# Mixing block: products regrouped into chains of 128-row and 64-row passes, and two of a step's norms applied by ScalarE

## The chip, the cores and the metric

One NeuronCore of a Trainium2 chip runs the whole kernel in one launch. The metric is the device time of that launch in microseconds (us); lower is better. Before the change it is 966.12 us, the median of three runs (963.08 to 966.35).

## What is computed

A small two-layer model on 64 samples of 48 tokens (16 image patches and 32 text tokens), 192 channels, all in float32. The part that the change touches is layer 0:

```
h  = [patches(x) + positions, txt]                      # 64 x 48 x 192
z  = layernorm(h)
u  = ln(z; ln1_w, ln1_b);  k, v = u Wk', u Wv';  r = sigmoid(u Wr')
y  = bi_wkv(decay/T, first/T, k, v)                     # two running sums over the tokens, forward and backward
z1 = z + (r * y) Wo'
w  = ln(z1; ln2_w, ln2_b)
h  = h + z1 + sigmoid(w Wr_f') * (relu(w Wk_f')^2 Wv_f')  # hidden width 768
h  = h + gelu(layernorm(h) W0' + b0) W1' + b1           # W0, W1: weights times sums of masks; hidden width 768
```

Layer 1 (quantized attention, a batch norm, and a choice of two of eight experts for each token) follows and is the same in both kernels.

## The kernel before

`mix_and_expand` does all of layer 0, and the first products of layer 1. The 64 samples go in eight groups of eight samples (384 tokens, three tiles of 128 tokens). Tokens lie on partitions for norms and for the output projections; channels lie on partitions for the other products. Each engine has its program written out by hand, and semaphores tie them together. A step `i` of the loop works on three groups at a time. TensorE (PE) does, in this order:

- `keys_values_receptance(i + 1)`: k, v and r of the next group from `hT`, into three pairs of PSUM banks;
- `embed(i + 2)`: the patches of the group after it, into the slot that k has left;
- `ffn_turn(i - 1)`: six transposes of the third norm's result;
- `attention(i)`: the projection with Wo;
- `ffn_up(i - 1)`: 192 to 768 for the second feed-forward;
- `mix_turn(i)`: six transposes of the second norm's result;
- `ffn_down(i - 1)`: 768 to 192, which waits for the gelus of ScalarE;
- `mix_up(i)`: 192 to 768, and the 192 to 192 product of the gate;
- `first_turn(i + 2)` and `mix_down(i)`.

192 channels are held as two halves of 96 partitions, so that each product over channels is two matmuls of 96 rows. Each float32 matmul shows in the trace as two instructions, called passes here. The third part of k, v and r (channels 128 to 191 of the output) is laid on partitions 0 to 63 for the first half of the samples and on 64 to 127 for the second.

VectorE (DVE) runs the loop `finish(i - 1)` (the output of the mixing feed-forward, with the third norm's moments), `prefixes(i + 1)` (the running maximum, L925), `finished(i - 1)` (applies the third norm, L890), `maxima(i + 1)` (L930 to L945), `place(i + 2)`, `mixed(i)` (adds the projection, takes the second norm's moments and applies it, L951 to L955 and L890), the two running sums (L963, L968), `first_moments(i + 2)`, `products`, `expanded(i - 1)`, `quotients`. GpSimd (POOL) forms `rs = (variance + eps)^-0.5` (L399) and some products. ScalarE (ACT) reads k, v and r out of PSUM (`keys`, L697 and L699, `values`, `receptance`), takes the exponentials (`decays`, `weights`, `shares`), then the gelus of group `i - 1`, `mix_turned(i)`, the first norm of group `i + 2` (L741), squares, the gate and the inputs of the group after it. A norm on the vector engine is one instruction per tile, `(x - mean) * rs`; the first norm is already applied by ACT, as `x * rs + nm`, with `nm = -mean * rs` from POOL.

Queues: the loads all go out from the queue of SyncE, in the order of the program, ahead of the loop.

Of the kernel before, what the change touches and what calls it, by code (L numbers as in the profile page):

```python
# [17 lines left out]
P = 128  # L18
# [156 lines left out]
def mix_and_expand(nc, straight, passed, a, sem, sb_, PS, H, ident, identb, ones, neghalf, win, wmax, SC, LAST, LA, Q, K, V,  # L175
# [5 lines left out]
    with scope:  # L181
# [19 lines left out]
        lnv = sb("lnv", [HC, 4, 2])  # L201
        wkvr = low(HC, [2, 3 * C]).rearrange("p c (w n) -> p c w n", w=3)
        wo = sb("wo", [P, 2, C])
        wkf = sb("wkf", [HC, 2, HID])
        wrf = sb("wrf", [HC, 2, C])
# [3 lines left out]
        w0 = sb("w0", [HC, 2, HID])  # L209
# [14 lines left out]
        hT = low(HC, [2, GT])  # L224
        hT2 = sb("hT2", [HC, 2, GT])
        xf = sb("xf", [HC, 2, GT])
# [27 lines left out]
        nm = sb("nm", [P, 1, NT])  # L254
# [9 lines left out]
        def slot(k):  # L264
            return PS[:, 2 * k:2 * k + 2, :]

# [29 lines left out]
        def embedding(g):  # L296
# [4 lines left out]
            "first", "second", "text0", "text1", "text2", "conv_w", "positions", "kvr_w", "mix_w", "alphas", "late", "win_in", "decfirst", "consts", "setup", "embedded",  # L301
# [5 lines left out]
        NL = 6  # L307
# [18 lines left out]
        with nc.Block() as block:  # L326
            @block.sync
            def _(sp):
                def load(dst, src, ready):
                    sp.dma_start(dst, src).then_inc(s[ready], 16)  # L330

                def patches(g):
                    load(patch(g), a["patches"][g], "second" if g == 1 else "first")
# [13 lines left out]
                load(lnv[:, :, :], a["ln"], "kvr_w")  # L347
                load(wkvr[:, :, :, :], a["w_kvr"], "kvr_w")
# [3 lines left out]
                load(cut[:, :], a["cut"], "alphas")  # L352
# [4 lines left out]
                load(wkf[:, :, :], a["Wk_f"], "mix_w")  # L357
                load(bfc[:, :], a["b_fc"], "late")
                load(bpr[:, :], a["b_proj"].to_broadcast([P, C]), "late")
                load(wrf[:, :, :], a["Wr_f"], "late")  # L360
                load(wvf[:, :, :], a["Wv_f"], "late")
                load(w0[:, :, :], a["w_fc"], "late")
# [96 lines left out]
            def _(pe):  # L459
                def turn(src, dst, turned):  # L460
                    for c in range(2):
                        for j in range(3):
                            mm = pe.transpose(dst[0:HC, c, j * P:(j + 1) * P], src[:, j, c * HC:(c + 1) * HC],
                                              ident[:, :])
                    mm.then_inc(s[turned], 1)

# [6 lines left out]

                def part(w, ps):

                    r = rows(ps)
                    for c in range(2):
                        pe.matmul(r[:, 0:GB, 0:T], wkvr[:, c, w, 0:P], hT[:, c, :], start=c == 0, stop=c == 1)  # L478
                    for half in range(2):
                        tok = slice(half * GT // 2, (half + 1) * GT // 2)  # L480
                        for c in range(2):
                            mm = pe.matmul(r[64 * half:64 * half + 64, GB:ROWS, 0:T], wkvr[:, c, w, P:C],
                                           hT[:, c, tok], start=c == 0, stop=c == 1)
                    mm.then_inc(s["kvr"], 1)
# [7 lines left out]
                def keys_values_receptance(g):  # L492
                    pe.wait_ge(s["hT"], g * 4 + 4)
                    if g >= 2:
                        pe.wait_ge(s["relu0"], (g - 1) * HCH)
                    part(0, slot(K_SLOT))
                    if g >= 2:
                        pe.wait_ge(s["gate"], g - 1)
                    part(1, slot(V_SLOT))
                    part(2, slot(R_SLOT))  # L500

                def attention(g):

                    pe.wait_ge(s["y"], g * 2 + 2)
                    if g == 0:
                        pe.wait_ge(s["mix_w"], 64)
                    for j, (Y, r0, nr) in enumerate(((YP, 0, 8), (YX, 0, 4), (YX, 4, 4))):
                        Y = Y[:, :, :]
                        up = Y[:, r0:r0 + nr, :].rearrange("p r t -> p (r t)")
                        low = Y[:, GB:ROWS, :].rearrange("p r t -> p (r t)")  # L510
                        o = slot(ATTN)[:, j // 2, (j % 2) * 256:(j % 2) * 256 + C]
                        pe.matmul(o, up, wo[:, 0, :], start=True, stop=False,
                                  skip_group_check=True)
                        if j == 0:
                            for q in (0, 64):
                                mm = pe.matmul(o[q:q + 64, :], low[q:q + 64, :], wo[q:q + 64, 1, :],
                                               start=False, stop=True, skip_group_check=True)
                        else:
                            q = 64 * (j - 1)
                            mm = pe.matmul(o, low[q:q + 64, :], wo[q:q + 64, 1, :],  # L520
                                           start=False, stop=True, skip_group_check=True)
# [6 lines left out]
                def ffn_up(g):  # L528
                    pe.wait_ge(s["xf"], g * 2 + 2)
                    if g == 0:  # L530
                        pe.wait_ge(s["w0_ready"], 3)
# [5 lines left out]
                    for m in range(HCH):  # L537
                        if g == EARLY and m == 4:
                            pe.wait_ge(s["h1"], NG)
                        for c in range(2):  # L540
                            mm = pe.matmul(slot(opened(g)[m // 2])[:, m % 2, 0:GT], w0[:, c, m * P:(m + 1) * P],  # L541
                                           xf[:, c, :], start=c == 0, stop=c == 1)
                        mm.then_inc(s["upf"], 1)
# [18 lines left out]
                def mix_up(g):  # L562
# [5 lines left out]
                    for m in range(HCH):  # L568
                        if g == END and m == 2:
                            pe.wait_ge(s["xf"], EARLY * 2 + 2)  # L570
                        for c in range(2):
                            mm = pe.matmul(slot(UP[m // 2])[:, m % 2, 0:GT], wkf[:, c, m * P:(m + 1) * P],  # L572
                                           hT2[:, c, :], start=c == 0, stop=c == 1)
                        mm.then_inc(s["up"], 1)
# [7 lines left out]
                    for j in range(3):  # L582
                        for c in range(2):
                            mm = pe.matmul(slot(GATE)[:, j // 2, (j % 2) * 256:(j % 2) * 256 + C],
                                           hT2[:, c, j * P:(j + 1) * P], wrf[:, c, :], start=c == 0, stop=c == 1)
# [59 lines left out]
                pe.wait_ge(s["kvr_w"], 32)  # L645
# [47 lines left out]
            def _(act):  # L693
# [49 lines left out]

                def first_inputs(g):
# [5 lines left out]
                def first_turned(g):  # L750
# [3 lines left out]
                    for c in range(2):  # L754
                        for j0, j1, t0, t1 in ((0, P, 0, TP), (P, GT, TP, T)):
                            act.activation(hT[:, c, :].rearrange("p (b t) -> p b t", t=T)[:, :, t0:t1],  # L756
                                           first_slot(g)[0:HC, c, j0:j1].rearrange("p (b t) -> p b t", t=t1 - t0),
                                           ACT.Identity, bias=lnv[:, 1, c:c + 1], scale=lnv[:, 0, c:c + 1]
                                           ).then_inc(s["hT"], 1)

                def mix_turned(g):
                    act.wait_ge(s["turned2"], g + 1)
                    for c in range(2):
                        act.activation(hT2[:, c, :], slot(MIX_TURN)[0:HC, c, 0:GT], ACT.Identity,  # L764
                                       bias=lnv[:, 3, c:c + 1], scale=lnv[:, 2, c:c + 1]).then_inc(s["hT2"], 1)

                def ffn_turned(g):
                    act.wait_ge(s["turned3"], g + 1)
                    for c in range(2):
                        act.activation(xf[:, c, :], slot(ffn_slot(g))[0:HC, c, 0:GT], ACT.Copy).then_inc(s["xf"], 1)  # L770
# [42 lines left out]
                act.wait_ge(s["kvr_w"], 32)  # L813
# [5 lines left out]
                for i in range(-1, END):  # L819
                    keys(i + 1)  # L820
# [1538 lines left out]
```

## Time and profile before

| | before |
|---|---|
| median of three runs | 966.12 us |
| the profiled execution | 966.58 us |
| its span, first to last instruction | 964.8 us |
| PE busy | 735.3 us (76%) |
| DVE busy | 659.0 us (68%) |
| ACT busy | 459.2 us (48%) |
| POOL busy | 270.4 us (28%) |
| mean granted TensorE clock | 0.808 of full speed |

The span is the time between the first and the last instruction; the profiled execution's own time holds 1.8 us more around it.
### The profile page before, as it was taken

The page shows a single profiled execution, that of the slowest core. Times are in us where ns is not written, and L with a number is a line of the kernel's source. Part 1 is how long each engine was busy: PE and PEld are TensorE (multiplying, and loading weights), DVE is VectorE, ACT ScalarE, POOL GpSimd, SP SyncE. Part 2 cuts the span into 40 slices and gives each one's busy share as a digit, 9 for nine tenths or more (in the row PEclk, how much of TensorE's full clock was granted, in tenths as well). Part 3 has the DMA queues.
Part 4 walks back from the last instruction along what each step waited for, and adds up shares of the span by engine and source line. Part 5 has one row for each costly group of instructions (what it writes and reads, how often), then busy time and mean ns, then how long its engine had stood idle before and what let it go on. Part 6 is the DMA issues. An engine that isn't in the chain of part 4 may idle for free. (4 is left out here: it accounts for less than half of the span.)

```text
span 964.8 us, 14474 instructions
## 1 busy us (share of the span) xinstructions
PE 735.3 (76%) x5189; PEld 572.9 (59%) x5190; DVE 659.0 (68%) x1182; ACT 459.2 (48%) x767; POOL 270.4 (28%) x224
## 2 busy tenths in 40 slices
PE   4949999999999999999646208620491699999990
PEld 3426677767768577776435107410391599999980
DVE  6899989998988993245585999788819522222225
ACT  3424555556565634344597948772530122222223
POOL 2313324150513230000001830000200366666650
PEclk8558999999999999999855555555555699999995
DMA  7200000000000000000000000000380011111117
GB/s 215 53 25 1 25 1 25 1 25 1 25 1 1 1 1 1 0 1 1 1 1 2 1 0 2 1 1 0 85 283 0 25 60 61 60 62 61 54 39 294
DMA packets 17428, 36.13 MB, mean 37 GB/s; under 512 B 4831, under 2 KB 11751, under 8 KB 17248
## 3 DMA queue, kind: packets, MB, share of 16 engines
q1 hardware_dynamic: 12096, 25.31, 8.4%
q0 software_dynamic: 5280, 10.14, 3.5%
q8 instruction: 32, 0.52, 0.2%
q14 instruction: 20, 0.16, 0.1%
HBM read 25.99 MB, written 10.13 MB: 37 GB/s over the span
## 5 line engine op out<-in xcount | busy, mean ns | idle before, releaser
L2221 ACT ACTIVATE xT<-PS 128x256 f32<-128x256 f32 x55 | 21.1, 383 | 155.9 <-PE PS L2167 155.9
L2194 PE MATMUL PS<-W,hT 128*128 x440 | 80.6, 327 | 0.0
L2270 DVE COPY yb<-PS 128x192 f32<-128x192 f32 x55 | 19.7, 357 | 88.6 <-PE PS L2194 88.6
L2150 POOL DMA_INDIRECT y_rows<-yb,rows_to x55 | 64.4, 1171 | 51.2 <-DVE yb L2270 36.1
L399 POOL TENSOR_TENSOR rs<-vp,neghalf 128x3 f32<-128x3 f32 x16 | 19.5, 1216 | 205.0 <-DVE vp L883 198.1
L2194 PEld LDWEIGHTS PS<-W,hT 128*128 128x128 f32 x440 | 70.2, 190 | 0.1
L572 PE MATMUL PS<-hT,wkf 96*128 96x384 f32 x192 | 65.9, 501 | 1.3 <-ACT hT L764 1.3
L1234 POOL TENSOR_TENSOR LA<-LA,rm 112x1152 f32<-112x1152 f32 x16 | 33.8, 2119 | 115.0 <-DVE rm L1461 115.0
L2144 POOL DMA_INDIRECT xb<-x_rows,rows_from x55 | 53.9, 981 | 40.8 <-POOLq L1821 24.4
L541 PE MATMUL PS<-xf,w 96*128 96x384 f32 x192 | 63.9, 489 | 0.0
L2180 PE MATMUL PS<-xT,Wb 128*128 128x128 f32 x440 | 59.9, 280 | 0.0
L2260 DVE COPY Wb<-W 128x768 f32 x55 | 30.9, 562 | 42.4 <-issue 25.3
L2180 PEld LDWEIGHTS PS<-xT,Wb 128*128 128x128 f32 x440 | 57.8, 197 | 0.2 <-issue 0.2
L572 PEld LDWEIGHTS PS<-hT,wkf 96*128 96x128 f32 x192 | 37.4, 197 | 26.4 <-issue 2.4
L541 PEld LDWEIGHTS PS<-xf,w 96*128 96x128 f32 x192 | 35.9, 190 | 24.7 <-issue 1.3
L592 PE MATMUL PS<-wvf,kf 128*128 128x192 f32 x288 | 48.7, 328 | 0.9 <-ACT kf L784 0.9
L553 PE MATMUL PS<-w,gl 128*128 128x192 f32 x288 | 48.1, 326 | 0.0
L478 PE MATMUL PS<-LA 96*128 96x384 f32 x96 | 45.0, 599 | 3.7 <-ACT LA L756 3.7
L1264 PE MATMUL PS<-KMX,Qi 32*48 32x96 bf16 x768 | 17.1, 274 | 40.2 <-ACT LA L1365 25.0
L592 PEld LDWEIGHTS PS<-wvf,kf 128*128 128x128 f32 x288 | 46.7, 190 | 1.7 <-ACT kf L784 1.2
L553 PEld LDWEIGHTS PS<-w,gl 128*128 128x128 f32 x288 | 46.6, 190 | 0.0
L621 PE MATMUL PS<-XT,win 96*96 96x384 f32 x128 | 43.7, 487 | 1.1 <-ACT XT L794 1.1
(353 smaller groups left out, 1806.3 us busy)
## 6 DMA issues: line engine op xcount, KB each, us to landing
yk<-y_rows SPq DMA_DIRECT2D x8, 576.0 KB, 7.4
W<-in_w SPq DMA_DIRECT2D x1, 3072.0 KB, 20.4
LA<-in_patches SPq DMA_DIRECT2D x7, 384.0 KB, 3.2
x_rows<-X SPq DMA_DIRECT2D x4, 576.0 KB, 18.8
out_dram<-H SPq DMA_DIRECT2D x4, 576.0 KB, 4.0
hc<-in_text SPq DMA_DIRECT2D x8, 192.0 KB, 2.4
W<-in_w SPq DMA_DIRECT2D x2, 768.0 KB, 9.4
W<-in_w SPq DMA_DIRECT2D x2, 512.0 KB, 13.7
```

The lines of the kernel that those rows point to most:

```text
L478: pe.matmul(r[:, 0:GB, 0:T], wkvr[:, c, w, 0:P], hT[:, c, :], start=c == 0, stop=c == 1)
L541: mm = pe.matmul(slot(opened(g)[m // 2])[:, m % 2, 0:GT], w0[:, c, m * P:(m + 1) * P], xf[:, c, :], start=c == 0, stop=c == 1)
L553: mm = pe.matmul(slot(CLOSE)[:, j // 2, (j % 2) * 256:(j % 2) * 256 + C], gl[:, m, j * P:(j + 1) * P], w1[:, m, :], start=m == 0 and j != ...
L572: mm = pe.matmul(slot(UP[m // 2])[:, m % 2, 0:GT], wkf[:, c, m * P:(m + 1) * P], hT2[:, c, :], start=c == 0, stop=c == 1)
L592: mm = pe.matmul(slot(DOWN)[:, j // 2, (j % 2) * 256:(j % 2) * 256 + C], kf[:, m, j * P:(j + 1) * P], wvf[:, m, :], start=m == 0 and j != ...
L621: mm = pe.matmul(slot(QK_SLOTS[k])[0:HC, h, 0:GT], win[:, c, m * HC:(m + 1) * HC], XT[:, c, g * GT:(g + 1) * GT], start=c == 0, stop=c == 1)
L1234: gp.tensor_tensor(out=rows(n), in0=rows(n), in1=bcast(rm[0:PP, n % 4, :], T, 2), op=ALU.subtract).then_inc(s["less"], 1)
L2144: gp.indirect_dma_start(xb[:, b % NX, :], None, x_src, bass.IndirectOffsetOnAxis(blocks["from"][:, b:b + 1], 0)).then_inc(s["x%d" % (b % N ...
L2150: gp.indirect_dma_start(Y_rows, bass.IndirectOffsetOnAxis(blocks["to"][:, b:b + 1], 0), yb[:, b % 2, :], None, bounds_check=2 * B * T - 1, ...
L2180: pe.matmul(out(k), Wb[:, par, k * P:(k + 1) * P], xT[:, par, 1 - half, :], start=m == 0, stop=False, skip_group_check=True)
L2194: mm = pe.matmul(PS[:, 6 + par, 0:C], hT[:, par, m * P:(m + 1) * P], W2[:, bass.ds(e * 4 + m, 1), :].rearrange("p a n -> p (a n)"), start= ...
L2260: v.tensor_copy(Wb[:, par, :], W1[:, bass.ds(e, 1), :].rearrange("p a n -> p (a n)")).then_inc(s["weights"], 1)
```

## The change

Three things are changed in `mix_and_expand`.

**Products.** The 192 channels are laid as 128 and 64 rows and no longer as 96 and 96. Of two neighbouring output tiles (`m` even and odd) the even one has its first 128 channels in the full pass and the last 64 in a pass on partitions 64 to 127; the odd one has channels 64 to 191 in the full pass and channels 0 to 63 in a pass on partitions 0 to 63. For that the transposes turn 128 columns that overlap (0 to 127 and 64 to 191), so that `x[:, 0]` and `x[:, 1]` hold both. The 64-row passes of a chain thus lie on alternating halves of the array. They are put together: three full products, then the three 64-row ones. `keys_values_receptance` does k, v and r together: three full products of their first 128 outputs, their three 64-row ones, then the same for the last 64 outputs; the semaphore for k is raised in the last of these chains. The waits that stood between k and v stand ahead of all now.

**Norms.** DVE no longer applies the second and third norm of a step. It forms `nm = -mean * rs` (three numbers per partition), and ACT applies `x * rs + nm`: the third norm between `keys` and `values`, the second after `shares` and ahead of the gelus. In the last group both stay on DVE.

**Loads.** Weights and vectors arrive in more pieces: `w_kvr` in 6 (was 1), `ln` in 4 (was 1) with five copies on DVE, `Wk_f` and `w_fc` in 6 each (was 1), `Wr_f` in 4 (was 1), `cut` in 2 (was 1).

```diff
                 def turn(src, dst, turned):
                     for c in range(2):
                         for j in range(3):
-                            mm = pe.transpose(dst[0:HC, c, j * P:(j + 1) * P], src[:, j, c * HC:(c + 1) * HC],
-                                              ident[:, :])
+                            mm = pe.transpose(dst[:, c, j * P:(j + 1) * P], src[:, j, c * 64:c * 64 + P], ident[:, :])
                     mm.then_inc(s[turned], 1)
+
+                def third(bank, w, x, k, done):
+
+                    for m in range(3 * k, 3 * k + 3):
+                        pe.matmul(bank(m), w[:, m * P:(m + 1) * P], x[:, m % 2, :],
+                                  start=True, stop=False, skip_group_check=True)
+                    for m in range(3 * k, 3 * k + 3):
+                        r = rest(m % 2)
+                        pe.matmul(bank(m), w[r, HID + m // 2 * P:HID + (m // 2 + 1) * P], x[r, 1 - m % 2, :],
+                                  start=False, stop=True, skip_group_check=True).then_inc(s[done], 1)
...
-                    part(0, slot(K_SLOT))
-                    if g >= 2:
                         pe.wait_ge(s["gate"], g - 1)
-                    part(1, slot(V_SLOT))
-                    part(2, slot(R_SLOT))
...
+                    for w in range(3):
+                        pe.matmul(up(w), wkvr[:, w, 0:P], hT[:, w % 2, :], start=True, stop=False, skip_group_check=True)
+                    for w in range(3):
+                        r = rest(w % 2)
+                        pe.matmul(up(w), wkvr[r, 3 + w // 2, 0:P], hT[r, 1 - w % 2, :],
+                                  start=False, stop=True, skip_group_check=True)
+                    for w in range(3):
+                        for half in range(2):
+                            pe.matmul(low(w, half), wkvr[:, w, P:C], hT[:, w % 2, tokens(half)],
+                                      start=True, stop=False, skip_group_check=True)
+                    for w in range(3):
+                        r = rest(w % 2)
...
+                        mm.then_inc(s["kvr"], 1)
...
-                        if g == END and m == 2:
-                            pe.wait_ge(s["xf"], EARLY * 2 + 2)
...
+                    if g == END:
+                        pe.wait_ge(s["xf"], EARLY * 2 + 2)
+                    for k in range(2):
+                        third(lambda m: slot(UP[m // 2])[:, m % 2, 0:GT], wkf, hT2, k, "up")
...
+                def middle_norms(g):
+                    act.wait_ge(s["nm2"], g + 1)
+                    if g:
+                        act.wait_ge(s["turned3"], g)
+                    for j in range(3):
+                        t = g * 3 + j
+                        act.activation(hx[:, j, :], x1[:, j, :], ACT.Identity, scale=rs[:, MIXED, t:t + 1],
+                                       bias=nm[:, MIXED, t:t + 1]).then_inc(s["norm2"], 1)
...
                 for i in range(-1, END):
                     keys(i + 1)
+                    if 1 <= i:
+                        forward_norms(i - 1)
                     values(i + 1)
...
                         shares(i + 1)
+                    if 0 <= i:
+                        middle_norms(i)
                     if 1 <= i:
                         gelus(i - 1)
...
+                def shifts(n, g, rstd, ready):
+
+                    r = three(g)
+                    v.wait_ge(s[rstd], g + 1)
+                    v.scalar_tensor_tensor(nm[:, n, r], mean[:, n, r, 0], -1.0, rs[:, n, r], ALU.mult, ALU.mult
+                                           ).then_inc(s[ready], 1)
...
                     if 1 <= i:
                         finish(i - 1)
+                        shifts(FFN, i - 1, "rstd3", "nm3")
                     prefixes(i + 1)
-                    if 1 <= i:
-                        finished(i - 1)
                     maxima(i + 1)
```

On PE, at the head of a step of the loop (`LA` is the memory that holds `hT` and the weights of k, v and r; `ident,hx` are transposes), before:

```order
L478 MATMUL PS<-LA 128x8x48 x2
L482 MATMUL PS<-LA 64x4x48 x4
L478 MATMUL PS<-LA 128x8x48 x2
L482 MATMUL PS<-LA 64x4x48 x4
L478 MATMUL PS<-LA 128x8x48 x2
L482 MATMUL PS<-LA 64x4x48 x4
L470 MATMUL PS<-cw,LA 128x192 x6
L463 MATMUL PS<-ident,hx 96x128 x6
```

and now:

```order
L540 MATMUL PS<-LA 128x8x48 x3
L543 MATMUL PS<-LA 128x8x48 x3
L547 MATMUL PS<-LA 64x4x48 x6
L552 MATMUL PS<-LA 64x4x48 x6
L514 MATMUL PS<-cw,LA 128x192 x6
L498 MATMUL PS<-ident,hx 128x128 x6
```

Before, k was complete after the first two rows, v after four, r after six; now all three complete in the fourth row.

On ACT, in the same step (a `waits` names the semaphores that the row waits for; `hT` in the last row is the copy `hT2`), before:

```order
L697 ACTIVATE LA<-PS 128x12x48 [waits p1_kvr,p1_d2,p1_mm]
L699 ACTIVATE LA<-PS 128x12x48
L697 ACTIVATE LA<-PS 128x12x48 [waits p1_kvr,p1_y]
L699 ACTIVATE LA<-PS 128x12x48
L715 ACTIVATE LA<-PS 128x576 [waits p1_kvr]
L770 ACTIVATE xf<-PS 96x384 [waits p1_turned3]
...
L733 ACTIVATE LA<-LA 128x1728 [waits p1_mm]
L775 ACT_TABLE_LOAD
L775 ACTIVATE gl<-PS,bfc 128x384 [waits p1_upf] x6
L764 ACTIVATE hT<-PS,lnv 96x384 [waits p1_turned2]
```

and now:

```order
L751 ACTIVATE LA<-PS 128x12x48 [waits p1_kvr,p1_d2,p1_mm]
L753 ACTIVATE LA<-PS 128x12x48
L812 ACTIVATE hx<-H,nm,rs 128x192 [waits p1_turned2,p1_nm3]
L812 ACTIVATE hx<-H,nm,rs 128x192 x2
L751 ACTIVATE LA<-PS 128x12x48 [waits p1_kvr,p1_y]
...
L787 ACTIVATE LA<-LA 128x1728 [waits p1_mm]
L804 ACTIVATE hx<-x,nm,rs 128x192 [waits p1_turned3,p1_nm2]
L804 ACTIVATE hx<-x,nm,rs 128x192 x2
L846 ACT_TABLE_LOAD
L846 ACTIVATE gl<-PS,bfc 128x384 [waits p1_upf] x6
L835 ACTIVATE hT<-PS,lnv 128x384 [waits p1_turned2]
```

Three norms stand between `keys` and `values`, and three more ahead of the gelus' table load, so the table load and all six gelus come behind the second norm.

## Rows read from the trace of the kernel before

**Rows 1.** Timeline of PE in one step: start us, us, line, tile, shape, count.
```profile
183.24 1.46 PE L478 MATMUL PS<-LA 96*128 96x384 f32 x4
184.63 0.88 PE L482 MATMUL PS<-LA 96*64 96x192 f32 x8
185.44 1.56 PE L478 MATMUL PS<-LA 96*128 96x384 f32 x4
...
190.03 2.22 PE L470 MATMUL PS<-cw,LA 128*128 128x192 f32 x12
...
192.73 0.49 PE L512 MATMUL PS<-wo,YP 128*128 128x192 f32 x2
...
194.67 0.59 PE L512 MATMUL PS<-wo,YX 128*128 128x192 f32 x2
...
195.71 8.01 PE L541 MATMUL PS<-xf,w 96*128 96x384 f32 x24
203.76 0.86 PE L463 MATMUL PS<-ident,hx 128*96 128x128 f32 x6
204.46 6.01 PE L553 MATMUL PS<-w,gl 128*128 128x192 f32 x36
210.31 7.91 PE L572 MATMUL PS<-hT,wkf 96*128 96x384 f32 x24
218.05 2.11 PE L584 MATMUL PS<-wrf,hT 96*128 96x192 f32 x12
...
226.62 1.46 PE L478 MATMUL PS<-LA 96*128 96x384 f32 x4
```

**Rows 2.** Timeline of the other engines in the same step; brackets: idle before, releaser.
```profile
185.64 0.65 ACT L697 ACTIVATE LA<-PS 128x576 f32<-128x576 f32 x1 [3.10 <-PE PS L482]
...
186.87 2.61 DVE L925 TENSOR_TENSOR_SCAN LA<-LA 128x1176 f32<-128x1176 f32 x1 [0.41 <-ACT LA L699]
...
190.24 1.38 DVE L930 TENSOR_TENSOR LA<-LA 128x1176 f32<-128x1176 f32 x1
...
199.18 1.28 ACT L775 ACT_TABLE_LOAD   x1
...
200.47 2.57 ACT L775 ACTIVATE gl<-PS,bfc 128x384 f32<-128x384 f32 x5
...
200.88 2.82 DVE L890 TENSOR_SCALAR hx<-x,mean,rs 128x192 f32<-128x192 f32 x3
...
215.47 1.42 ACT L741 ACTIVATE hn<-hc,nm,rs 128x192 f32<-128x192 f32 x3 [9.58 <-POOL nm L413]
```

**Rows 3.** Timeline of PE in the expert stage: 64-row passes, and the next row.
```profile
800.93 0.72 PE L2185 MATMUL PS<-xT,Wb 64*128 64x128 f32 x8
801.58 0.33 PE L2166 MATMUL PS<-ident,xb 128*128 128x128 f32 x1
```

**Rows 4.** Timeline of PE: start of the first of six like steps, and their end.
```profile
94.66 1.46 PE L478 MATMUL PS<-LA 96*128 96x384 f32 x4
...
355.62 0.49 PE L512 MATMUL PS<-wo,YP 128*128 128x192 f32 x2
```

**Rows 5.** Timeline ahead of the loop, all engines, the first group.
```profile
21.31 2.90 PE L478 MATMUL PS<-LA 96*128 96x384 f32 x4 [1.95 <-ACT LA L756]
...
25.81 0.65 ACT L697 ACTIVATE LA<-PS 128x576 f32<-128x576 f32 x1 [0.70 <-PE PS L482]
...
27.10 2.61 DVE L925 TENSOR_TENSOR_SCAN LA<-LA 128x1176 f32<-128x1176 f32 x1 [3.14 <-ACT LA L699]
```

**Rows 6.** Busy time by window: length, PE, PEld, DVE, ACT, POOL, PE clock, DMA share, GB/s.
```profile
54.00:56.00 2.00, 0.23 (x1) 0.24 (x2) 1.97 (x5) 0.26 (x1) 0.00 (x0) 0.97 0.00 0
56.00:58.00 2.00, 2.00 (x8) 0.99 (x7) 2.00 (x1) 1.48 (x3) 0.00 (x0) 0.50 0.00 0
...
78.00:80.00 2.00, 2.00 (x5) 1.16 (x4) 1.97 (x6) 0.00 (x0) 1.76 (x2) 0.56 0.00 0
```

**Rows 7.** Timeline of PE: the first long run of matmuls after a wait.
```profile
74.63 6.67 PE L572 MATMUL PS<-hT,wkf 96*128 96x384 f32 x12 [1.32 <-ACT hT L764]
```

More of the change, by code:

```diff
@@ L253, in mix_and_expand @@
         rs0 = sb("rs0", [P, NT])
-        nm = sb("nm", [P, 1, NT])
+        nm = sb("nm", [P, 3, NT])
         nm0 = sb("nm0", [P, NT])
@@ L472, in embed @@
                     mm.then_inc(s["embedded"], 1)
[L474 to L484, printed above, removed]
                 def first_turn(g):
@@ L495, in keys_values_receptance, with up, low, tokens @@
                         pe.wait_ge(s["relu0"], (g - 1) * HCH)
-                    part(0, slot(K_SLOT))
-                    if g >= 2:
                         pe.wait_ge(s["gate"], g - 1)
-                    part(1, slot(V_SLOT))
-                    part(2, slot(R_SLOT))
+                    def up(w):
+                        return rows(slot((K_SLOT, V_SLOT, R_SLOT)[w]))[:, 0:GB, 0:T]
+                    def low(w, half):
+                        return rows(slot((K_SLOT, V_SLOT, R_SLOT)[w]))[64 * half:64 * half + 64, GB:ROWS, 0:T]
+                    def tokens(half):
+                        return slice(half * GT // 2, (half + 1) * GT // 2)
+                    for w in range(3):
[10 more added lines that the diff above has]
+                        r = rest(w % 2)
+                        for half in range(2):
+                            mm = pe.matmul(low(w, half), wkvr[r, 3 + w // 2, P:C], hT[r, 1 - w % 2, tokens(half)],
+                                           start=False, stop=True, skip_group_check=True)
+                        mm.then_inc(s["kvr"], 1)
                 def attention(g):
@@ L536, in ffn_up @@
                         pe.wait_ge(s["gate"], NG)
-                    for m in range(HCH):
-                        if g == EARLY and m == 4:
+                    for k in range(2):
+                        if g == EARLY and k == 1:
                             pe.wait_ge(s["h1"], NG)
[L540 to L543, printed above, removed]
+                        third(lambda m: slot(opened(g)[m // 2])[:, m % 2, 0:GT], w0, xf, k, "upf")
                 def ffn_down(g):
@@ L567, in mix_up @@
                         pe.wait_ge(s["qk_in"], 4)
-                    for m in range(HCH):
-                        if g == END and m == 2:
-                            pe.wait_ge(s["xf"], EARLY * 2 + 2)
[L571 to L574, printed above, removed]
+                    if g == END:
+                        pe.wait_ge(s["xf"], EARLY * 2 + 2)
+                    for k in range(2):
+                        third(lambda m: slot(UP[m // 2])[:, m % 2, 0:GT], wkf, hT2, k, "up")
                     if g == 0:
@@ L581, in mix_up @@
                         pe.wait_ge(s["h2"], g)
[L582 to L585, printed above, removed]
+                    turns = ((0, 0), (2, 1), (1, 0))
+                    for j, odd in turns:
+                        pe.matmul(slot(GATE)[:, j // 2, (j % 2) * 256:(j % 2) * 256 + C],
+                                  hT2[:, odd, j * P:(j + 1) * P], wrf[:, odd, :], start=j != 1, stop=False,
+                                  skip_group_check=True)
+                    for j, odd in turns:
+                        r = rest(odd)
+                        mm = pe.matmul(slot(GATE)[:, j // 2, (j % 2) * 256:(j % 2) * 256 + C],
+                                       hT2[r, 1 - odd, j * P:(j + 1) * P], wrf[r, 1 - odd, :], start=False, stop=True,
+                                       skip_group_check=True)
                     mm.then_inc(s["gatemm"], 1)
```

134 lines of the change are left out of this document (89 added, 45 removed), and 2 rows, old and new, of the table s.

## The prediction

> **What bounds the kernel now.** I read the table of busy time first, then the timeline of PE over one step of the loop, then those of the other engines over the same step. In the timeline of PE every group starts where the one before it ends: from 183.24 to the same place of the next step at 226.62 the step takes 43.38 us, and the only gap is before the turn of the second norm [rows 1]. That gap is small: `ffn_up` begins at 195.71, its 24 passes take 7.74 us as the 24 of `mix_up` do (210.31 to 218.05), so it is done at 203.45, and the turn starts at 203.76, 0.3 us later [rows 1]. It waits for DVE, whose second norm begins at 200.88 and takes 2.82 us [rows 2]. So PE sets the step, and right behind it, with 0.3 us to spare, runs a chain from k to the second norm. Both have to be costed: less work on PE is worth only what that chain allows.
>
> The chain: ACT starts to read k at 185.64, which is 2.40 us into the step; DVE's running maximum starts 1.23 us later, at 186.87; `maxima` starts at 190.24; then come the sums and the moments of `mixed`, POOL's power, and the norm at 200.88 [rows 2]. The turn is 20.52 us into the step and `ffn_down` 21.22; from there to the end of the step 22.16 us of PE follow without a wait [rows 1].
>
> **What a pass and a change of shape cost.** 36 passes of 192 columns take 5.85 us (204.46 to 210.31), 0.163 each; 24 of 384 columns take 7.74, 0.323 each [rows 1]. In `attention` four passes that change shape twice take 1.04 us (194.67 to 195.71) where four alone would be 0.65: 0.19 us for a change [rows 1]. The eight 64-column passes take 0.81 us (184.63 to 185.44); less one change that is 0.62, or four times 0.16: they run two at a time [rows 1]. Row halves do the same in the expert stage: eight 64-row passes of 128 columns take 0.65 us, less one change 0.46, which is four times 0.109 (two thirds of 0.163) [rows 3]. So three 64-row products (six passes) on halves that alternate need four pass times: one half has two products, the other one.
>
> **PE's work, part by part.**
> - `mix_up` and `ffn_up`: twice (6 + 4) x 0.323 + 2 x 0.19 = 7.22 for 7.74, so -0.52 each, -1.04 a step.
> - k, v and r: 10 x 0.323 + 10 x 0.163 + 4 x 0.19 = 5.62, for 6.79 (183.24 to 190.03) [rows 1]: -1.17.
> - `attention`: 6 x 0.163, twice 2 x 0.163, 3 x 0.19: 2.20 for 2.98 (192.73 to 195.71) [rows 1]: -0.78.
> - the gate: 10 x 0.163 + 0.38 = 2.01 for 1.96: +0.05.
>
> Together -2.94 us a step. Transposes of 128 columns for 96 move as many columns of `ident`: nothing. If halves did not overlap, each chain of three would take 0.65 us more with 384 columns; if changes of shape were free, k, v and r would take 4.86.
>
> The Trainium skill ("TensorEngine Tiling (Array Packing)", Theoretical Speedup) gives up to 2x for a contraction of at most 64. By it alone the six passes would cost three pass times, and a step would save some 1 us more on PE. The rows show the two at a time but also the 0.19 for each change, so I go by the rows.
>
> **The chain, part by part.** k is now complete only in the fourth chain: 6 x 0.323, 4 x 0.323, 6 x 0.163, 2 x 0.163 and three changes are 5.11 us; ACT started 0.20 after k's last group (185.44, 185.64) [rows 1, 2], so it starts 5.31 us into the step for 2.40: **+2.91**. PE feels it at once: `embed` needs the slot of k, free at 5.31 + 1.23 = 6.54, while its own products are done at 5.62, a wait of 0.9 us. DVE's running maximum waits too. After it the third norm is gone from DVE: the scan ends at 189.48 and `maxima` began at 190.24 [rows 2], so **-0.73** with a small wait kept. The third norm on ACT (1.42 for three, as the first norm [rows 2]) ends 8.0 us into the step, when PE has just come through `embed`: no wait. The second norm took 2.88 from 200.88 to the turn at 203.76; now it is a DVE instruction on three numbers (0.17), a handover and 1.42 on ACT, 1.69 in all: **-1.19**. Net +0.99: the turn starts 21.5 us into the step. PE, faster, gets there at 9.25 + 2.20 + 7.22 = 18.7 (9.25 is 6.55 and the 2.70 from 190.03 to 192.73 [rows 1]). It now waits 2.8 us.
>
> What is queued behind the norm on ACT is worse. The table load (1.28 from 199.18) and the gelus (0.51 apart, 2.57 for five) [rows 2] ran while DVE applied the norm. Now they come behind it: norms end at 21.42, load 1.29, two gelus 1.09: 23.8, and `ffn_down` needs two of them. It starts at 23.9 for 21.22, so PE waits another 1.7 us after its transposes. From there the old 22.16 less 0.52 plus 0.05: **45.57 us a step, +2.19**. What DVE gains is idle time; it is through with the second norm at 20.0 where it was at 20.46, so the first norm of group `i + 2` and the squares behind it are not late.
>
> **The sum with the clock as it is.** Six steps run from 94.66 to 355.62 [rows 4]; the first two took 44.29 (94.66 to 183.24 [rows 1, 4]), so 2 x 1.28 + 4 x 2.19 = +11.3. Ahead of them, at the lower clock, passes take twice as long (2.90 us for four, 1.46 in the loop), k came 4.5 us after the start (21.31 to 25.81), and DVE waited for it (3.14 us before 27.10) [rows 1, 5]. With 2 x 2.91 less the handovers that is +5.4 on a chain that DVE carries through; the second norm gives back 2.65 on DVE: +2.8. The many small loads lengthen the queue ahead of k's weights, but PE waited there for ACT's copy of the first norm (1.95 us before 21.31), not for a load [rows 5]: I take 0, bounds 0 and 1. Behind the loop three products and the last projection save 0.78 + 3 x 0.52 = 2.3, of which a wait for `xf` that was ahead of the third product of the last `mix_up` and is now ahead of all takes some back: -1.1. Sum +13.0.
>
> **The clock.** From about 18.7 to 23.9 us into each step PE now does six transposes (0.70) and waits 4.5 us. The trace has a like place: between 54 and 56 us PE was busy 0.23 us, and the granted clock, at the upper level until then (0.97 over that window), was 0.50 from there on [rows 6]. It rose again about 5.1 us after a long run of matmuls began at 74.63 (mean 0.56 in 78 to 80, so at 79.76) [rows 6, 7]. The step of before has no such gap [rows 1]. So I expect a fall in most steps: at the dearest 5.1 us at the lower level, 2.6 us lost, at the cheapest nothing; I take 1.5, since the fall can come with part of the time already waited away. Six steps: **+9** (0 to 15).
>
> The Trainium skill ("TensorE: Matmul & The Clock Gate", HAM oscillation) says that waits between bursts of matmuls bring the clock down anew each time. By it the dearer case holds; without it the sum is the cheaper one.
>
> 966.6 (the profiled execution, 0.5 above the median of 966.1) + 13.0 + 9 = 988.6; against the median **988 us**. A difference under 0.5% is about what a measurement of this kernel can't tell from none.
>
> **Rivals.**
> 1. *The chain grows, the clock stays.* 966.1 + 13 = 979. For it: the gaps are split by transposes, and each part is under 3 us. Against: the fall in [rows 6].
> 2. *Faster: PE stays the bound.* If k came no more than 0.7 us later, or the gelus did not stand behind the norm, `ffn_down` would start before 21.7 and the step would be under 43.4. With PE alone, 43.4 - 2.9 + 0.9 = 41.4: six steps -12 or more, the end -2.3, the start +2.8: 954. For it: PE is the bound now, and DVE loses 3.2 us a step (0.73 + 2.82 less two shifts). By the 2x of the Trainium skill ("TensorEngine Tiling (Array Packing)", Theoretical Speedup) it would be some 6 us less again. Against: the order on PE and ACT, which puts both behind.
> 3. *No change.* A chain shorter than I count by 2 us a step, with no fall of the clock: 966. Each part has a row, so I give it little.
> 4. *Worse.* The clock also falls around the wait for k's slot, k, v and r run at the lower level and k is later by up to 5 us: 1,000 to 1,015.
>
> **How the numbers follow.** Clock falls (979 to 999): 0.55, at 988. Rival 1 (973 to 984): 0.22. Rival 2: 0.10. Rival 3: 0.05. Rival 4: 0.08. The range leaves out rivals 2 and 4 and most of 3: 973 to 1000. Faster 0.10, same 0.05, slower 0.85.
>
> **What would show it.** In the changed kernel's steady steps: 45.5 us or more from one start of k to the next; ACT's first read of k 5.3 us in; `mix_turn` at 21.5 behind ACT's norm; `ffn_down` at 23.9 behind a gelu; a chain of three 384-column remainders in 1.3 us and two changes; a granted clock below 1.0 in windows behind `ffn_down`'s start. I am wrong if the turn starts before 20 us into the step, if the gelus' table load runs before the norm, or if PE has no gap of over 1 us there.

## The result and the profile after

The changed kernel takes 1004.11 us (median of 4 runs, 1003.04 to 1005.07) for 966.04 before: ratio 1.0401, 95% interval 1.0378 to 1.0424. It is slower, as forecast, but by 38 us where 22 were forecast, and outside the range of 973 to 1000.

The page of the changed kernel, its first lines (busy us, share of the span, instructions):

```profile
span 1001.2 us, 14522 instructions
## 1 busy us (share of the span) xinstructions
PE 714.7 (71%) x5189; PEld 555.5 (55%) x5190; DVE 654.1 (65%) x1165; ACT 474.0 (47%) x806; POOL 269.2 (27%) x224
```

PE is busy 20.6 us less, though part of its time is now spent at the lower clock, and the span is 36.4 us longer: what has grown is waiting. The timeline of PE in the step that answers to [rows 1]:

```profile
196.62 2.10 PE L540 MATMUL PS<-LA 128*128 128x384 f32 x6
198.65 1.55 PE L543 MATMUL PS<-LA 64*128 64x384 f32 x6
200.13 1.20 PE L547 MATMUL PS<-LA 128*64 128x192 f32 x12
201.26 0.87 PE L552 MATMUL PS<-LA 64*64 64x192 f32 x12
203.18 2.22 PE L514 MATMUL PS<-cw,LA 128*128 128x192 f32 x12 [1.05 <-ACT LA L753]
...
207.95 2.20 PE L504 MATMUL PS<-xf,w 128*128 128x384 f32 x6
...
220.11 1.54 PE L498 MATMUL PS<-ident,hx 128*128 128x128 f32 x6 [4.85 <-ACT hx L804]
222.47 8.68 PE L604 MATMUL PS<-w,gl 128*128 128x192 f32 x36 [0.82 <-ACT gl L846]
230.98 2.10 PE L504 MATMUL PS<-hT,wkf 128*128 128x384 f32 x6
...
246.70 1.78 PE L540 MATMUL PS<-LA 128*128 128x384 f32 x5
```

The step takes 50.08 us (246.70 less 196.62) for 43.38. The products are as cheap as forecast: k, v and r are through in 5.5 us, `ffn_up` (six, six, six and six passes from 207.95) by about 215.2. Then PE stands still for 4.85 us ahead of the turn of the second norm, which starts 23.49 us into the step, and for 0.82 ahead of `ffn_down`, at 25.85. Its 36 passes take 8.51 us (222.47 to 230.98) for 5.85 [rows 1]. The other engines in the same step (it answers to [rows 2]):

```profile
201.93 0.65 ACT L751 ACTIVATE LA<-PS 128x576 f32<-128x576 f32 x1 [7.94 <-PE PS L552]
203.15 2.61 DVE L1007 TENSOR_TENSOR_SCAN LA<-LA 128x1176 f32<-128x1176 f32 x1 [2.19 <-ACT LA L753]
205.80 1.38 DVE L1012 TENSOR_TENSOR LA<-LA 128x1176 f32<-128x1176 f32 x1
...
216.31 2.26 POOL L460 TENSOR_TENSOR LA<-LA 128x1176 f32<-128x1176 f32 x1
216.37 2.22 DVE L995 SCALAR_TENSOR_TENSOR nm<-mean,rs 128x3 f32<-128x3 f32 x1
218.52 2.60 DVE L1048 TENSOR_TENSOR_SCAN LA<-LA 128x1176 f32<-128x1176 f32 x1
218.63 1.42 ACT L804 ACTIVATE hx<-x,nm,rs 128x192 f32<-128x192 f32 x3 [4.50 <-DVE nm L995]
220.07 1.28 ACT L846 ACT_TABLE_LOAD   x1
221.37 2.94 ACT L846 ACTIVATE gl<-PS,bfc 128x384 f32<-128x384 f32 x6
```

ACT reads k 5.31 us into the step, as forecast. The surprise is L995: DVE's instruction on three numbers takes 2.22 us. The same line takes 0.17 for the third norm, at 200.80 in this step. At 216.37 it starts 0.06 us behind POOL's product for the running sums (L460, 2.26 us) and ends with it.

Busy time by window in the same step, in the columns of [rows 6]:

```profile
214.00:216.00 2.00, 1.26 (x6) 0.38 (x3) 1.93 (x8) 0.13 (x1) 0.95 (x1) 1.00 0.00 0
216.00:218.00 2.00, 0.00 (x0) 0.00 (x0) 1.93 (x2) 0.00 (x0) 2.00 (x2) 0.87 0.63 192
218.00:220.00 2.00, 0.00 (x0) 0.00 (x0) 2.00 (x2) 1.37 (x3) 0.57 (x1) 0.50 0.26 103
...
226.00:228.00 2.00, 2.00 (x9) 2.00 (x8) 2.00 (x6) 0.00 (x0) 1.78 (x2) 0.57 0.00 0
228.00:230.00 2.00, 2.00 (x14) 2.00 (x13) 1.97 (x4) 0.00 (x0) 1.92 (x3) 1.00 0.00 0
```

The granted clock, 1.00 at 214 to 216, goes to the lower level during the wait and comes back at about 227.7, well into `ffn_down`. It does so once in each of the first five steps, and twice in the sixth (below). Grouped by line over the loop, `ffn_down` after (216 passes, busy us, mean ns):

```profile
L604 PE MATMUL PS<-w,gl 128*128 128x192 f32 x216 | 48.9, 400 | 5.0 <-ACT gl L846 5.0
```

and before:

```profile
L553 PE MATMUL PS<-w,gl 128*128 128x192 f32 x216 | 36.1, 326 | 0.0
```

12.8 us in six steps, 2.1 a step.

### The profile page after: what moved, and what is told of

It reads as the page before. It is cut to its first block and busy times, and to the rows that moved or that the text cites. A ratio compares the mean times of both kernels' runs of the same rounds, so it can differ in the third digit from the quotient of the medians.

```text
span 1001.2 us, 14522 instructions
## 1 busy us (share of the span) xinstructions
PE 714.7 (71%) x5189; PEld 555.5 (55%) x5190; DVE 654.1 (65%) x1165; ACT 474.0 (47%) x806; POOL 269.2 (27%) x224
## 5 line engine op out<-in xcount | busy, mean ns | idle before, releaser
L434 POOL TENSOR_TENSOR rs<-vp,neghalf 128x3 f32<-128x3 f32 x16 | 17.2, 1072 | 246.5 <-DVE vp L958 246.5
L604 PE MATMUL PS<-w,gl 128*128 128x192 f32 x288 | 60.9, 381 | 5.0 <-ACT gl L846 5.0
L604 PEld LDWEIGHTS PS<-w,gl 128*128 128x128 f32 x288 | 58.8, 230 | 7.4 <-ACT gl L846 6.1
L498 PE MATMUL PS<-ident,hx 128*128 128x128 f32 x96 | 18.6, 347 | 42.9 <-ACT hx L804 40.6
L498 PEld LDWEIGHTS PS<-ident,hx 128*128 128x128 f32 x96 | 14.4, 177 | 48.6 <-ACT hx L804 44.9
L985 DVE SCALAR_TENSOR_TENSOR gate<-gate,PS 128x576 f32<-128x576 f32 x8 | 6.0, 753 | 54.1 <-PE PS L646 54.0
L751 ACT ACTIVATE LA<-PS 128x576 f32<-128x576 f32 x16 | 10.3, 647 | 64.1 <-PE PS L552 52.9
L2278 PE MATMUL PS<-xT,Wb 64*128 64x128 f32 x440 | 39.9, 300 | 0.0
```

Source lines behind the costliest of these rows:

```text
L498: mm = pe.transpose(dst[:, c, j * P:(j + 1) * P], src[:, j, c * 64:c * 64 + P], ident[:, :])
L604: mm = pe.matmul(slot(CLOSE)[:, j // 2, (j % 2) * 256:(j % 2) * 256 + C], gl[:, m, j * P:(j + 1) * P], w1[:, m, :], start=m == 0 and j != ...
L2278: mm = pe.matmul(out(2 * half + m), Wb[r, par, ID + m * P:ID + (m + 1) * P], xT[r, par, half, :], start=False, stop=True, skip_group_check ...
```

## The experiments

Two theories stood against each other for the loss that the forecast lacked. One: POOL's product and DVE's three-number instruction exclude each other, and PE's wait grows by those 2 us. The other: the wait is as long as it is because k comes late, or because the clock falls, and the 2.22 is only how the profile shows an instruction that was going to wait anyway. Times "before" are those of the kernel before on the same chip in the same set, 966.7 to 966.9 us.

**1. POOL's product waits until DVE has formed the shift.** The changed kernel with one wait:

```diff
                         gp.wait_ge(s["v_in"], g * 2 + 2)
+                        if 0 <= i < END:
+                            gp.wait_ge(s["nm2"], i + 1)
                         gp.tensor_tensor(out=flat(EV[:, :, :]), in0=flat(E2[:, :, :]), in1=flat(VV[:, :, :]),
```

> POOL's product for the running sum (the one that ran beside DVE's three-number instruction of the second norm) waits until that instruction is done. Theory, contention: the instruction of 2.22 us falls to about 0.2, the turn of the second norm starts 21.5 us into a step for 23.5, and a step of 49.5 us becomes 47.4: 1004 less 12 gives 992, and some us less if the shorter wait lets the clock stay up more often (985). Rival, the instruction is slow by itself: it stays at 2.2, the time stays at 1004.

Measured: 993.54 us, ratio 1.0277 (1.0250 to 1.0304). DVE and POOL in a like step, a timeline:

```profile
216.49 0.16 DVE L997 SCALAR_TENSOR_TENSOR nm<-mean,rs 128x3 f32<-128x3 f32 x1
216.56 2.61 DVE L1050 TENSOR_TENSOR_SCAN LA<-LA 128x1176 f32<-128x1176 f32 x1
...
216.82 4.41 POOL L462 TENSOR_TENSOR LA<-LA 128x1176 f32<-128x1176 f32 x1 [0.36 <-DVE nm L997]
...
221.19 1.30 POOL L468 TENSOR_TENSOR LA<-LA 128x576 f32<-128x576 f32 x1
221.26 3.70 DVE L1055 TENSOR_TENSOR_SCAN LA<-LA 128x1176 f32<-128x1176 f32 x1 [2.09 <-POOL LA L462]
```

The instruction is back at 0.16, the turn starts at 21.43 us into the step and `ffn_down` at 23.79: the 21.5 and 23.9 of the prediction. The collision has moved, though: now POOL's product starts 0.26 us behind DVE's scan and takes 4.41 us, that is, to the scan's end (219.17) and then its own 2.1. So the theory of exclusion holds, both ways round. The six steps take 284.7 us for 296.4, 11.7 less; but ahead of the loop the same wait costs time, and the loop starts at 100.11 for 97.41. The clock still falls: `ffn_down` is busy 49.6 us in six steps for 48.9.

**2. The norms alone.** The kernel before, with ACT's norms and DVE's shifts as in the diff, and the old products.

> The kernel of before with the second and third norm of a step applied by ScalarE, products as they were. Theory, chain: k comes 2.4 us into the step as before; the norm is 0.73 + 1.19 earlier and 2.05 later, so the turn starts at 20.6 and the gelus behind it let the next products start at 23.0: a step of 45.2 us for 43.4, 966 + 4 x 1.8 + 2 x 0.9, less nothing ahead of the loop: about 975. Rival, the norms are harmless and the products are the whole loss: 962 to 966, since DVE and the turn have less to wait for.

Measured: 987.8 us, ratio 1.0218 (1.0192 to 1.0244): missed. The turn starts at 21.20: DVE waits 0.96 us for the power of the third norm before it can form its shift, so the running maximum starts 4.26 us into the step for 3.63 before, and the second shift takes 2.22 here too. A step lasts 45.73 us where the clock stayed up, and 47.14 to 47.65 in the other four full ones. The expectation had no fall in it: `ffn_down` is busy 45.3 us in six steps for 36.1, with PE waiting 0.72 to 0.91 us ahead of the six transposes and 1.50 to 1.59 behind them.

**3. The products alone.** The changed kernel, with DVE applying both norms as before.

> The changed kernel with both norms back on DVE, where they stood before. Theory, chain: k is read 5.3 us into the step, the turn starts 23.4 us into it and the next products at 24.1, as the gelus are no longer behind the norm: a step of 45.8 us with the clock up, plus 0 to 2 us where it falls: 966 + 13 + 5 ahead of the loop = 984, up to 994 with the falls. Rival, the late k is harmless and PE's saving counts: a step of 41 to 43, 955 to 965.

Measured: 988.15 us, ratio 1.0223 (1.0184 to 1.0261), between the 984 and the 994 expected. Steps of 47.05 to 47.39. Each half of the change costs 21 us by itself, both 38. The running maximum starts 6.53 us into the step for 3.63 before, the third norm behind it makes PE wait 1.28 us for its turn, and the second norm 3.30 us. The turn starts 23.43 us into the step for 20.52 before: it is later by the 2.91 us by which k is, with no gelu behind a norm. The wait is longer than that because PE's new products bring it there sooner.

**4. PE kept busy in the wait.** Seven idle products (14 passes) ahead of the turn:

```diff
                 def mix_turn(g):
+                    if 1 <= g < END:
+                        pe.wait_ge(s["var2"], g + 1)
+                        for k in range(7):
+                            pe.matmul(slot(MIX_TURN)[:, 0, 0:GT], w0[:, 0:P], xf[:, 0, :], start=True, stop=True,
+                                      skip_group_check=True)
                     pe.wait_ge(s["norm2"], g * 3 + 3)
```

> The changed kernel with seven products whose results nobody reads, put into the wait for the second norm in the loop (PE does 4.5 us of idle matmuls there from the time the moments are known). Theory, the clock falls because PE stands still: it stays at 1.0 through the loop, the 36 passes behind it take 5.85 us for 8.5 or 7.4, and a step of 49.5 becomes 47.4: 992. Rival, the clock falls for other reasons (the 64-row and 64-column passes): it falls as before, 1004 or more.

Measured: 992.53 us, ratio 1.0259 (1.0227 to 1.0291), as expected. Timeline of PE, one step:

```profile
212.04 4.78 PE L613 MATMUL PS<-xf,w 128*128 128x384 f32 x14
216.96 0.87 PE L498 MATMUL PS<-ident,hx 128*128 128x128 f32 x6
219.33 6.12 PE L604 MATMUL PS<-w,gl 128*128 128x192 f32 x36 [1.49 <-ACT gl L851]
```

The turn (23.49) and `ffn_down` (25.86) start where they did, but the 36 passes take 5.95 us: the granted clock is 1.0 from 85.7 to 345.1. So the fall costs 11.6 us in the changed kernel, and work that computes nothing gives it back.

**5. k first.** The changed kernel with the chains of k ahead of those of v and r:

```diff
-                    for w in range(3):
-                        pe.matmul(up(w), wkvr[:, w, 0:P], hT[:, w % 2, :], start=True, stop=False, skip_group_check=True)
+                    for group in ((0,), (1, 2)):
+                        for w in group:
+                            pe.matmul(up(w), wkvr[:, w, 0:P], hT[:, w % 2, :], start=True, stop=False,
+                                      skip_group_check=True)
...
```

> The changed kernel with k in chains of its own ahead of those of v and r (two changes of shape more). Theory, chain: ACT reads k some 2.7 us into the step for 5.3, the running maximum starts at 4.4 (DVE's first three-number instruction is then what it waits for), the turn of the second norm 2.1 us earlier, at 21.4, the next products at 23.7; the clock still falls: a step of 47.5 to 48 for 49.5, and 2 to 4 us less ahead of the loop: 988. Rival, lateness of k is covered by something else: 1004 or more, as PE does 0.8 us more.

Measured: 990.26 us, ratio 1.0235 (1.0211 to 1.0259). The turn starts at 21.20, 2.3 us earlier, though the shift still takes 2.2, and `ffn_down` at 23.56. The clock falls as before (`ffn_down` is busy 51.4 us in six steps for 48.9).

**6. The gelus and `ffn_down` ahead of the second norm.** k's order is that of the change:

```diff
-                    if 0 <= i:
-                        mix_turn(i)
                     if 1 <= i:
                         ffn_down(i - 1)
+                    if 0 <= i:
+                        mix_turn(i)
...
-                    if 0 <= i:
-                        middle_norms(i)
                     if 1 <= i:
                         gelus(i - 1)
+                    if 0 <= i:
+                        middle_norms(i)
```

> The changed kernel with the gelus ahead of the second norm on ACT and ffn_down ahead of the second norm's turn on PE. Theory, chain: PE comes to ffn_down 18.6 us into the step without a wait, to the turn at 24.5 (the norm is there at 23.5), to the next products at 26.5: a step of 42.2 us, no fall of the clock in the loop: 961. Rival, the new passes themselves are slow or the norms on ACT cost elsewhere: the step stays above 43.4 and the time above 966.

Measured: 974.63 us, ratio 1.0094 (1.0064 to 1.0124): the direction holds, the size missed. Timeline of PE, the rows of one step with a wait:

```profile
206.85 6.12 PE L604 MATMUL PS<-w,gl 128*128 128x192 f32 x36 [1.30 <-ACT gl L846]
...
214.95 2.20 PE L504 MATMUL PS<-hT,wkf 128*128 128x384 f32 x6 [1.33 <-ACT hT L835]
...
225.87 6.12 PE L646 MATMUL PS<-wvf,kf 128*128 128x192 f32 x36 [0.79 <-ACT kf L855]
```

Three short waits have taken the long one's place: the gelus stand behind `shares`, which waits for late k; `mix_up` for ACT's copy of the turn; `mix_down` for the squares, which stand behind the first norm. The step is 44.90 us, and with waits of this size the clock stays at 1.0 (119.9 to 341.8).

**7. Edits 1, 5 and 6 together.**

> The order of the run with ffn_down first, with k in chains of its own and POOL's product held back until the three-number instruction is done. Theory: the step is PE's by then (42.1 us), so these two give little in the loop; they give 3 us ahead of it: 957 to 960. Rival, the chain still binds: the step falls by another 2 us, 948.

Measured: 964.71 us, ratio 0.9979 (0.9966 to 0.9991): missed, 957 to 960 were expected. Steps of 42.93 us from the third on (the second takes 46.17, with 1.71 us of waiting ahead of `ffn_down`). `ffn_down` starts at 18.15 with no wait. PE still waits 1.32 us ahead of `mix_up` and 0.60 ahead of `mix_down`, and the loop starts at 97.96, later and not earlier than the 96.33 of experiment 6.

**8. Edit 1 on the kernel before**: POOL's product waits for the second norm there.

> The kernel of before with POOL's product held back until DVE has applied the second norm. Theory, contention: the three instructions of the norm take about 1.0 us for 2.8, the turn waits no longer, 0.3 us a step and up to 0.9 in two of them: 963 to 965. Rival, DVE's 0.9 us each are their own price: 966 and 2.8 us as before.

Measured: 970.25 us, ratio 1.0042 (1.0027 to 1.0056): missed. The kernel before has the collision too. Its timeline, POOL's product and the start of the norm's row [rows 2]:

```profile
200.75 2.26 POOL L425 TENSOR_TENSOR LA<-LA 128x1176 f32<-128x1176 f32 x1
```

With the wait, DVE's second norm takes 0.96 us and not 2.82, as the theory says, and the turn starts at 20.31. But the timeline goes on:

```profile
203.20 0.96 DVE L892 TENSOR_SCALAR hx<-x,mean,rs 128x192 f32<-128x192 f32 x3
204.07 2.60 DVE L965 TENSOR_TENSOR_SCAN LA<-LA 128x1176 f32<-128x1176 f32 x1
204.33 4.41 POOL L427 TENSOR_TENSOR LA<-LA 128x1176 f32<-128x1176 f32 x1 [1.24 <-DVE hx L892]
...
208.77 3.70 DVE L970 TENSOR_TENSOR_SCAN LA<-LA 128x1176 f32<-128x1176 f32 x1 [2.09 <-POOL LA L427]
```

The 2 us are paid at the scan instead, the first norm is late, and `mix_down` starts at 37.95 (37.43 before). I had priced the wait at the place it cured and not at the next one.

**9 and 10. The same order, with and without ACT's norms.** Edits 5 and 6 without edit 1; and the same with DVE's norms.

> The changed kernel with k's chains ahead of those of v and r, and with the gelus ahead of the second norm on ACT and ffn_down ahead of the turn on PE; POOL's product EV runs beside DVE's three-number instruction as in the changed kernel (before, in the version with all three edits, it waited for it). Theory (the second norm has slack once it stands behind ffn_down, so the 2 us of contention cost nothing where they are): the three-number instruction takes 2.2 us again, the turn still starts right behind ffn_down at 24.1 us into the step, and the two scans take 2.6 us each without a wait. The first norm's numbers then leave POOL 14.0 us behind the start of the three-number instruction (in the changed kernel 216.37 to 230.32) for 14.3 in the version with all three edits, so PE's wait ahead of mix_down shrinks from 0.6 to 0.3: step 42.6, total 960 to 964. Rival (the contention costs 2 us wherever it is): step 44.9, total 975.

Measured: **962.85 us**, ratio 0.9958 (0.9944 to 0.9971), within the 960 to 964 expected, steps of 42.61 from the third on. DVE and POOL, then PE, in one step:

```profile
201.37 2.26 POOL L460 TENSOR_TENSOR LA<-LA 128x1176 f32<-128x1176 f32 x1
201.43 2.22 DVE L997 SCALAR_TENSOR_TENSOR nm<-mean,rs 128x3 f32<-128x3 f32 x1
203.57 2.59 DVE L1050 TENSOR_TENSOR_SCAN LA<-LA 128x1176 f32<-128x1176 f32 x1
...
220.61 6.12 PE L648 MATMUL PS<-wvf,kf 128*128 128x192 f32 x36 [0.28 <-ACT kf L857]
```

The 2.22 is still there and now costs PE nothing, since the norm stands behind `ffn_down`: with the collision left where it was, the steps are 0.32 us shorter than in experiment 7, which moved it. Of the waits of experiment 6 the first is gone, the last is 0.28.

> The same order as its neighbour in this set (k's chains first, gelus and ffn_down ahead of the second norm), but DVE applies the second and third norm as in the kernel before: the new products without the norms' part. Theory (with the order mended PE is the bound, and what DVE has more to do comes back only through the first norm): the third norm is done about 8.2 us into the step, when PE comes to its turn (8.20), so no wait there; DVE has 0.7 us more for the third norm and 0.6 more for the second (2.82 for 2.2), so the first norm is 1.3 us later and PE waits 1.3 us more ahead of mix_down: step 43.9, total 967 to 971. Rival (ACT's norms are worth nothing): same as its neighbour, 960 to 964. Other rival (the third norm is late and PE waits for its turn as with the products alone, where the turn started at 10.05): step 44.5 or more, total 972.

Measured: 966.96 us, ratio 1.0004 (0.9988 to 1.0020), at the lower end of the 967 to 971 expected, steps of 43.71, with a wait of 0.42 us in the gate and 0.89 ahead of `mix_down`. Here the new products gain nothing that can be measured; with ACT's norms both together gain 0.4%.

## Why the prediction was wrong

Right were the sign, the mechanism (PE behind a chain from k through the second norm to the gelus) and most of its terms:

- PE's products: k, v and r 5.5 us (5.62 forecast), `attention` 2.07 (207.95 less 205.88; 2.20 forecast), `ffn_up` some 7.2 (7.22 forecast).
- k: read at 5.31 us as forecast, `embed` at 6.56 (203.18 less 196.62; 6.54 forecast).
- From the turn to `ffn_down`: 2.36 us (2.4 forecast).
- Behind the loop: the rest of the span is 607.4 us (1001.2 less 393.83) for 609.2 (964.8 less 355.62): -1.8 (-1.1 forecast).

**Right by luck** is the start of the loop: 97.41 for 94.66, +2.75, where +2.8 was forecast as 5.4 for k less 2.65 for the second norm. DVE around that norm, ahead of the loop, before:

```profile
68.84 2.90 DVE L890 TENSOR_SCALAR hx<-x,mean,rs 128x192 f32<-128x192 f32 x3 [0.74 <-POOL rs L399]
71.66 2.59 DVE L963 TENSOR_TENSOR_SCAN LA<-LA 128x1176 f32<-128x1176 f32 x1
```

and now:

```profile
72.27 2.22 DVE L995 SCALAR_TENSOR_TENSOR nm<-mean,rs 128x3 f32<-128x3 f32 x1 [0.74 <-POOL rs L434]
74.42 2.60 DVE L1048 TENSOR_TENSOR_SCAN LA<-LA 128x1176 f32<-128x1176 f32 x1
```

k brought +3.43 and not +5.4 (72.27 less 68.84). ACT first reads it at 29.24 for 25.81, as the clock had risen within the products (its mean is 0.71 from 24 to 28 us, 0.50 in the kernel before), and the second k adds nothing. The second norm gave back 0.68 (2.90 less 2.22) and not 2.65, by the step that failed. The two errors cancel, and DVE's sums start 2.76 us later (74.42 for 71.66). The many small loads, taken as nothing, did cost next to nothing: the first product of k, v and r starts at 21.57 for 21.31.

**The step that failed** is the price of the second norm: "now it is a DVE instruction on three numbers (0.17), a handover and 1.42 on ACT, 1.69 in all: -1.19". From the start of the shift (216.37) to the turn (220.11) it is 3.74 us. The handover and ACT's 1.42 were right, the 0.17 was 2.22. So the net of the chain was not +0.99 but +2.97, and the turn came at 23.49, not at 21.5. Six steps by 2.05: 12.3 us. Experiment 1 shows it: with the collision moved, turn and `ffn_down` come at the forecast places, the six steps are 11.7 us shorter, and the kernel is 10.6 us faster.

The row that should have warned me was there. Grouped by line over the loop, DVE's norms in the kernel before (second, then third):

```profile
L890 DVE TENSOR_SCALAR hx<-x,mean,rs 128x192 f32<-128x192 f32 x18 | 16.6, 973 | 1.2 <-POOL rs L399 0.7
...
L890 DVE TENSOR_SCALAR hx<-H,mean,rs 128x192 f32<-128x192 f32 x18 | 5.7, 369 | 1.6 <-POOL rs L399 1.6
```

One line, one shape, 0.92 us a tile against 0.32 (busy time over 18). The 2.82 us of [rows 2] was no price of a norm: some 0.95 was the norm, and the rest POOL's product, which starts at 200.75, just ahead of it: both follow POOL's power, which ends there. I took the 2.82 away with the norm; the wait in it belongs to whatever stands in that place. The Trainium skill ("SBUF — State Buffer", Who interferes with whom) says that VectorE and GpSimd share one pair of ports under an exclusive lock, and that of a VectorE operation with two SBUF inputs and a GpSimd operation that reads SBUF the one that starts second is blocked until the first is done. The trace agrees in both directions, with 2.22 for 0.17 on DVE and 4.41 for 2.26 on POOL. For the norm (L890), which reads one tensor and numbers per partition, experiment 8 shows it: 0.96 us for 2.82 once POOL's product is out of the way.

**The term that was too small** is the clock: "I take 1.5" a step, dearest 2.6. It is 2.1 (12.8 us in six steps); 3.8 us more in all. Experiment 4 puts the fall at 11.6 us. That PE waits 2 us longer than I had it is not the reason: in experiment 1 the waits are as forecast, and the fall costs as much.

With these sizes, and with the end as measured, the sum is 988.6 + 12.3 + 3.8 - 0.7 = 1004.0, for a profiled execution of 1003.0: 1 us is left over. If what experiments 1 and 4 gave back added up, the kernel without collision and fall would take 1004.1 - 10.6 - 11.6 = 981.9, near the 979 of the first rival; no run has both edits, so this is an estimate. Its fourth rival gave this time by another cause, a fall around the wait for k's slot. The trace has no fall there in the first five steps: the spells begin at 118.5, 169.7, 217.5, 268.7 and 316.4 us, each in the wait ahead of the second norm's turn. Only in the sixth, which has no `embed`, did it also fall early, behind a wait of 2.35 us for the third norm:

```profile
354.00:356.00 2.00, 2.00 (x9) 2.00 (x8) 1.97 (x2) 1.98 (x6) 0.00 (x0) 0.50 0.00 0
356.00:358.00 2.00, 2.00 (x12) 0.88 (x10) 2.00 (x3) 1.99 (x2) 0.00 (x0) 0.65 0.00 0
```

It falls once more at 367.6, ahead of the turn. k, v and r ran at the upper level in all six, so that outcome, to which I gave 0.08, did not come by its own cause.

The second rival named what would make the change faster: k early, and the gelus not behind the norm. Experiments 5 to 7 and 10 bear out the two conditions; its 954 they did not reach, as waits for ACT's copy of the turn (1.32 us) and for the squares took their place, and 962.85 is what is left. One estimate beside the sum was also too small: by the prediction's own pass times, one pass time less in each chain of 64-row passes would be 1.8 us a step (five chains of 0.323 and one of 0.163) and not "some 1 us", so that the "some 6 us less again" of that rival should have read 11. The forecast does not use it.

## What to carry to other kernels

A duration in a trace is work plus whatever held it. Before a long instruction is replaced by a short one, compare it with the same line elsewhere; where one place is three times as dear, price the wait as part of the place, and look for a POOL operation that ends with it. Delaying the other party moves the collision and does not remove it: in experiment 1 to a place where it cost PE little (10.6 us gained), in experiment 8 to one where it cost 3.4 us. Giving the result slack removes its price (experiment 10). And in a chain that feeds several consumers, first finish what the longest one needs: the change took some 2.9 us of work a step from PE and made the step 5.9 us longer (49.40 on average, 393.83 less 97.41 over six, for 43.49), until k, the gelus and `ffn_down` were put ahead again.

## What was not expected of the hardware

- DVE and POOL: an instruction on three numbers took 2.22 us beside a product of POOL that had started 0.06 us earlier, 0.17 otherwise. A product of POOL took 4.41 us behind a scan of DVE that had started 0.26 us earlier, 2.26 otherwise.
- The clock fell in each step of the changed kernel, in a wait of 3.5 to 4.9 us, and was back 2.9 to 5.4 us after `ffn_down` had begun. Keeping PE on idle products in that wait made the kernel 11.6 us faster. In experiment 2 it fell too, in four of the five full steps, with PE's waits at 0.8 us ahead of the transposes and 1.5 behind them; in experiment 10, with waits of at most 1.71 us that stand apart, it did not.
- 64-row passes on alternating halves cost as worked out from the eight 64-row passes of [rows 3]: six of 384 columns in 1.48 us (198.65 to 200.13), four pass times of 0.323 and one change of 0.19.
